# Sums, tanh and inverses in smaller pieces, with the order of work of every engine remade

**Profiler page.** The page is one execution under the profiler, slowest core; times in us unless marked ns, Lnnn a source line. Parts: engine busy times, 40 slices in busy tenths (PEclk is TensorE's granted clock), DMA queues, the critical chain, the costliest instruction groups (busy, mean ns, idle before and its releaser), DMA issues.

```text
span 216.2 us, 3471 instructions; the slowest of 8 cores (208.5 to 216.2 us)
## 1 busy us (share of the span) xinstructions
PE 191.8 (89%) x1403; PEld 93.3 (43%) x1403; DVE 108.5 (50%) x186; ACT 113.4 (52%) x162; POOL 44.4 (21%) x53
## 2 busy tenths in 40 slices
PE   6997199889999996979699999999997899999980
PEld 3584056444334433444244336444541465343430
DVE  5531834798593346777497003340344152571382
ACT  2456056436465862448388343782793059386240
POOL 2469911100000000120000000900400053232310
PEclk9999659999999999999699999999999699999997
DMA  5976000000000070007000000620080000010011
GB/s 100 265 144 221 0 3 0 3 5 1 3 3 4 15 178 0 3 6 179 15 0 0 0 3 4 148 44 3 11 198 10 0 3 2 1 24 3 0 23 23
DMA packets 8280, 8.92 MB, mean 41 GB/s; under 512 B 6152, under 2 KB 7112, under 8 KB 8264
## 3 DMA queue, kind: packets, MB, share of 16 engines
q1 hardware_dynamic: 7976, 8.42, 17.0%
q10 hardware_dynamic: 288, 0.28, 0.4%
HBM read 7.99 MB, written 0.57 MB: 40 GB/s over the span
## 4 chain that ended last, share of the span: by engine, by line
PE 53%; DVE 16%; DMA 15%; SPq 6%; issue 3%; POOL 2%; ACT 2%; DVEq 0%; ACTq 0%; POOLq 0%
PE psum L989 11%; PE psum L1001 10%; PE psum L939 9%; PE psum L928 8%; DVE mx L733 7%; DMA rden<-rec_rows 7%; DMA hid<-in_last 4%; PE psum L894 4%; SPq L303 3%; PE psum L1025 3%; POOL stat L394 2%; DMA g<-mneg 2%; PE psum L964 2%; DMA rec_rows<-rec 2%; DVE sn L754 1%
## 5 line engine op out<-in xcount | busy, mean ns | idle before, releaser
L733 DVE TENSOR_REDUCE mx<-psum 128x4 f32<-128x992 f32 x32 | 36.6, 1184 | 9.2 <-PE psum L964 9.1
L426 ACT ACTIVATE prob<-psum 124x992 f32<-124x992 f32 x32 | 30.4, 999 | 13.7 <-PE psum L939 13.4
L410 ACT ACTIVATE hid<-psum 128x992 f32<-128x992 f32 x32 | 30.2, 1003 | 6.9 <-PE psum L928 6.7
L939 PE MATMUL psum<-g,nst 64*124 64x496 f32 x128 | 31.8, 615 | 2.1 <-DMA g<-mneg 1.9
L989 PE MATMUL psum<-hid,w 128*64 128x496 f32 x128 | 29.9, 607 | 0.1
L928 PE MATMUL psum<-n2st,experts 64*128 64x496 f32 x128 | 29.7, 590 | 0.1
L1001 PE MATMUL psum<-prob,nn 124*64 124x496 f32 x128 | 28.6, 584 | 0.1
L374 POOL TENSOR_TENSOR tanh<-tanh 124x256 f32<-124x256 f32 x12 | 8.7, 726 | 76.0 <-DVE tanh L709 75.8
L394 POOL TENSOR_TENSOR stat<-stat,root 124x4 f32<-124x4 f32 x8 | 8.1, 1014 | 76.2 <-DVE stat L677 76.0
L419 ACT ACTIVATE yt<-psum,biases 128x496 f32<-128x496 f32 x16 | 10.8, 674 | 23.1 <-PE psum L989 23.1
L434 ACT ACTIVATE ut<-psum 128x496 f32<-128x496 f32 x16 | 9.4, 585 | 18.6 <-PE psum L1001 18.6
(11 more groups left out here) (107 smaller groups left out, 213.4 us busy)
## 6 DMA issues: line engine op xcount, KB each, us to landing
rden<-rec_rows SPq DMA_DIRECT2D x8, 496.0 KB, 6.3
experts<-in_experts SPq DMA_DIRECT2D x1, 516.0 KB, 7.4
hid<-in_last SPq DMA_DIRECT2D x1, 516.0 KB, 8.8
xin<-in_x SPq DMA_DIRECT2D x1, 512.0 KB, 10.1
w<-in_W2T SPq DMA_DIRECT2D x1, 512.0 KB, 6.4
out<-xt SPq DMA_DIRECT2D x8, 62.0 KB
const<-in_const SPq DMA_DIRECT2D x1, 420.0 KB, 8.7
prob<-in_maps SPq DMA_DIRECT2D x1, 384.0 KB, 6.4
```

Source lines behind the costliest of these rows:

```text
L410: nc.scalar.activation(hid[:, e, :, :], banks_of(f"l1_{e}", p)[:, :, 0:PAIR], ACT.Relu).then_inc(drained[f"l1_{e}"], 1)
L426: nc.scalar.activation(prob[0:HALF, i, :].rearrange("p (k n) -> p k n", k=2), banks_of(f"s{i}", p)[0:HALF, :, 0:PAIR], ACT.Exp, scale=ATTN ...
L733: V.tensor_reduce(to[:, :, :, b], banks_of(f"mx{i}", p)[:, :, 0:PAIR].rearrange("p r (k s) -> p r k s", k=2), AX.X, ALU.max).then_inc(drai ...
L939: last = mm(banks_of(f"s{i}", p)[0:HALF, par, 0:PAIR], nst[rows, p % 2, b, tt, 0:HALF], g[rows, p % 2, 2 * four:2 * four + 2, b * TOKENS:( ...
```

**Starting point.**

| what | value |
|---|---|
| time, median of 3 runs | 216.09 us (215.67 to 216.49) |
| time of the profiled execution | 218.03 us |
| its slowest core (core 2), first to last instruction | 216.2 us |
| the other cores | 208.5 to 214.9 us |
| TensorE busy | 191.8 us, 89% |
| ScalarE (ACT) busy | 113.4 us, 52% |
| VectorE (DVE) busy | 108.5 us, 50% |
| GpSimd (POOL) busy | 44.4 us, 21% |

**Computes.**

```python
# 1. additive attention in a window of 9; 256 - 9 + 1 = 248 tokens are left
key = einsum('nwsc,cu->nwsu', x_win, W_key); qry = einsum('nwc,cu->nwu', x_ctr, W_qry)
score = einsum('nwsu,u->nws', tanh(qry[:, :, None, :] + key + b), v)
h = einsum('nwsc,nws->nwc', x_win, softmax(score, axis=2))
# 2. attention with 8 heads of width 64 over the 248 tokens, of the layernormed h, added to h
A = softmax(einsum('bshc,bthc->bsth', q, k) * SCALE, axis=2)
h = h + einsum('bsth,bthc->bshc', A, val).reshape(B, S, H * C) @ Wout + bout
# 3. mixture of 8 experts (hidden 256), each token takes the best 2, of the layernormed h, added to h
h = h + sum_e combine[..., e] * (relu(n @ W1[e] + b1[e]) @ W2[e] + b2[e])
```

**Patch.**

`FIRST_PARTS` is 3: VectorE makes all three parts of pair 0's sums, and GpSimd starts with pair 1. GpSimd's calls are one part each, each with a signal of its own, and ScalarE takes the tanh of every pair in three parts. The inverses of a pair are spread by four DMAs instead of two: two for batch 0 of the pair, two for batch 1, each pair of DMAs with its own semaphore, so that `normalise(p, b)` waits for its own batch. The lists of all engines and the banks are new.

```diff
+FIRST_PARTS = 3
+TANH_PARTED = (0, 1, 2, 3)
...
-        rec_spread = [sem("rec_spread0"), sem("rec_spread1")]
+        rec_spread = [[sem(f"rec{slot}_spread{b}") for b in range(2)] for slot in range(2)]
...
+        def sums(p):
+
+            return PARTS * (p + 1) - FIRST_PARTS
+
+        def tanhs(p, part):
+
+            done = sum(PARTS if j in TANH_PARTED else 1 for j in range(p))
+            return done + (part + 1 if p in TANH_PARTED else 1)
...
-            def spread_inverses(p):
+            def spread_inverses(p, b):
 
                 hold(sp, rec_stored[p % 2], 16 * (p // 2 + 1))
-                for b in range(2):
-                    hold(sp, normalised[b], p - 1)
+                hold(sp, normalised[b], p - 1)
+                half = HP * TOKENS
                 for par in range(2):
-                    sp.dma_start(rden[C * par:C * par + C, p % 2, :, :, :].rearrange("p b h s -> p (b h s)"),
-                                 rec_rows[p, par:par + 1, :].broadcast_to([C, 2 * HP * TOKENS])
-                                 ).then_inc(rec_spread[p % 2], 16)
+                    sp.dma_start(rden[C * par:C * par + C, p % 2, b, :, :].rearrange("p h s -> p (h s)"),
+                                 rec_rows[p, par:par + 1, half * b:half * b + half].broadcast_to([C, half])
+                                 ).then_inc(rec_spread[p % 2][b], 16)
...
-            def query_plus_key(p):
+            def query_plus_key(p, part):
...
-                for part in range(0 if p else PARTS - 1, PARTS):
-                    last = sum_part(nc.gpsimd, p, part)
-                last.then_inc(t_summed, 1)
+                sum_part(nc.gpsimd, p, part).then_inc(t_summed, 1)
...
-                hold(act, t_summed, p - 1)
+                hold(act, t_summed, sums(p - 2))
                 if p == 2:
-                    hold(act, first_summed, PARTS - 1)
+                    hold(act, first_summed, FIRST_PARTS)
...
-                hold(dve, rec_spread[p % 2], 32 * (p // 2 + 1))
+                hold(dve, rec_spread[p % 2][b], 32 * (p // 2 + 1))
...
-            set_up(); first_sums(0); first_sums(1); set_up_maps(); set_up_products(); softmax_shift(0)
-            set_up_experts(); softmax_norm(0); softmax_shift(1); softmax_norm(1); band_weights(0); variance1(0)
+            set_up(); first_sums(0); first_sums(1); first_sums(2); set_up_maps(); softmax_shift(0)
+            softmax_norm(0); set_up_products(); band_weights(0); softmax_shift(1); softmax_norm(1)
+            set_up_experts(); variance1(0); band_weights(1); softmax_shift(2); norm1(0); softmax_norm(2)
...
-                    hold(pe, tanh_done, p + PARTS if p else r // PART + 1)
+                    hold(pe, tanh_done, tanhs(p, r // PART))
```

More of the change, by code:

```diff
@@ new lines, in _ @@
+            row_max(1, 5); row_max(1, 6); maxima(1, 0); attend_sum(0, 1); attend_sum(0, 3); h_rows(2)
+            score(1, 0); score(1, 4); score(1, 5); score(1, 1); norm1_cols(2); maxima(1, 1); attend_sum(1, 2)
+            attend_sum(1, 0); gram(2, 1); score(1, 6); score(1, 3); row_max(2, 4); score(1, 2); row_max(2, 5)
+            gram(2, 0); row_max(2, 7); score(1, 7); row_max(2, 6); row_max(2, 2); attend_sum(1, 1)
+            attend_sum(1, 3); maxima(2, 1); row_max(2, 3); row_max(2, 1); row_max(2, 0); project(0)
@@ new lines, in _ @@
+            window_sum(3); score(2, 3); score(2, 6); score(2, 2); score(2, 7); maxima(2, 0); h_rows(3)
+            h2_rows(0); h2_centred(0); attend_sum(2, 1); attend_sum(2, 3); norm1_cols(3); score(2, 0)
+            norm2_cols(0); gram(3, 0); gram(3, 1); layer1(0, 3); row_max(3, 1); layer1(0, 0); row_max(3, 6)
+            layer1(0, 2); row_max(3, 3); layer1(0, 1); layer1(0, 7); row_max(3, 4); layer1(0, 5); row_max(3, 2)
+            layer1(0, 6); gate(0); score(2, 4); row_max(3, 0); score(2, 5); row_max(3, 7); layer1(0, 4)
@@ new lines, in _ @@
+            score(2, 1); row_max(3, 5); maxima(3, 0); layer2(0, 3); layer2(0, 0); layer2(0, 2); attend_sum(2, 2)
+            layer2(0, 1); attend_sum(2, 0); project(1); maxima(3, 1); expert_rows(0, 0); h2_rows(1)
+            h2_centred(1); expert_rows(0, 1); score(3, 0); score(3, 4); score(3, 1); score(3, 7); score(3, 2)
+            score(3, 6); score(3, 3); norm2_cols(1); score(3, 5); attend_sum(3, 0); attend_sum(3, 1)
+            attend_sum(3, 2); attend_sum(3, 3); project(2); layer1(1, 1); layer1(1, 6); gate(1); layer1(1, 4)
```

178 lines of the change are left out of this document (84 added, 94 removed), and 57 rows, old and new, of the table PE_ORDER.

**Forecast.** Bounds: a chain of waits in the window stage, then TensorE's work with a few holes. Sum: 216.2 - 5.3 - 3.0 - 1.5 - 1.2 + 0.9 = 206.1, less 0.1: 206.0 us; range 201.0 to 212.5 us.

**Outcome.** The kernel now needs 6.5% less time.

The changed kernel takes 202.18 us (median of 4 runs, 201.4 to 202.73), the kernel before 216.29 us beside it. The ratio is 0.9354, with a 95% interval of 0.9305 to 0.9402: 14 us faster. The forecast was 206.0 us, with a range from 201.0 to 212.5 us. Sign and range were right; the size was not, by 4 us, most of it behind the first `gram`, and the cause given for the largest term there was right only in part.

What follows compares the result with a forecast made beforehand.

Steps and rivals of the forecast that it cites:

- the largest term there: Attention stage, 80 to 106 us: cover for pair 0's inverses lets 3.0 of 5.1 us of TensorE holes go.
- The wait for the expert weights: Window stage: `set_up_experts` moved behind pair 1's softmax, so pair 0's softmax no longer waits for `last_in`; -5.3 us.
- The two `sn`: Window stage: pair 0's two `sn` run while GpSimd sums, taking 2.67 us as before and ending at 20.9 us.
- the sum by rows: Window stage: pair 1's `sn` taken at the 0.37 us of the trace, as GpSimd was done by then.
- the sum by the rule: Window stage: by the shared-port lock pair 1's `sn` could each wait for one GpSimd sum, 3.2 us worse.
- The holes behind it: TensorE's holes after the first `gram`: -3.0 us of 5.1 at 80 to 106 us, -1.5 of 2.2 at 160 to 175 us.
- cover for pair 0's inverses: Attention stage: about 21 us of TensorE work before `project(0)` covers the 16.7 us wait for its inverses; -3.0 us.
- The clock: Whole kernel: fewer holes mean fewer clock falls; a third of the 3.5 us lost, -1.2 us.
- Three fewer warming products are worth nothing by themselves: Window stage: going from 35 to 32 warming products was given no gain or loss.
- The slower rival, the clock: Late window-stage holes lower the clock under row maxima and scores, work taking 1.77 times as long; 218.3 us, chance 0.05.
- The tail: End of the kernel: `weigh(3,3)` moved ahead of expert pair 2's sums on VectorE, delaying the last sum; +0.9 us.
- the span less 0.1 us for the median: Whole kernel: the forecast median is the summed span, 206.1 us, less 0.1 us, giving 206.0 us.

Runs made afterwards that it cites:

- the two other executions with the old start: Kernel before with only the inverses spread by batch, 211.87 us; kernel before with the changed kernel's pieces under the old lists and banks, 211.93 us.
- the moved call alone: Kernel before with only `set_up_experts` (subtraction of the expert weights) moved behind pair 1's softmax: 212.61 us, ratio 0.9857.
- all pieces and the move: Changed kernel's parts, semaphores and waits under the kernel before's lists and banks, with `set_up_experts` moved behind pair 1's softmax: 208.33 us, ratio 0.9646.

**Why the prediction was right, and by how much it was off.**

**The wait for the expert weights: right.** Predicted 5.3 us for the window stage, measured 6.3 on the profiled cores and on the median. That comparison flatters the change: against the 37.0 us of the two other executions with the old start it is 4.9 us, of which the moved call alone gives 3.0. Its steps one by one, on the profiled core: VectorE's three sums took 0.970 us each (predicted 0.975); GpSimd started pair 1 at 13.64 us (13.15); `ssum` came at 17.94 us (17.8); `sn` ended at 21.51 us (20.9). From there to the first `gram` it took 10.6 us, where I had left the 12.2 us of before and bounds from 10.5: steps that I charged at the lowered clock ran at the full one, the spreading in 0.67 us where the old chain had 1.22. But that is so on two cores of eight, 5 and 7. On the six others the clock fell at 20 to 25 us, the spreading took 1.22 to 1.23 us, and from `sn`, which ended at 19.8 to 20.6 us, to the first `gram` it took 12.0 us, my value to 0.2 us. TensorE's wait for `sn` was the same on all eight, 2.6 us; why the clock fell behind it on six cores and not on two is not shown.

**The two `sn`: right in kind, low in size.** 2.67 us predicted, 3.07 measured. The new list puts them 0.03 us behind the start of one of GpSimd's sums, which costs a full wait for the first (1.43 us) and another for the second. The run with GpSimd held shows that this is the cause. The other `sn`, `set_up_experts` and GpSimd's power in the changed kernel, in order of time:

```profile
26.35 0.37 DVE L769 TENSOR_TENSOR sn<-sexp,srec 63x72 f32<-63x72 f32 x2
...
26.64 1.22 DVE L656 TENSOR_TENSOR experts<-experts,hid 128x1032 f32<-128x1032 f32 x1
...
28.34 1.02 POOL L406 TENSOR_TENSOR stat<-stat,root 124x4 f32<-124x4 f32 x1 [3.47 <-DVE stat L692]
...
31.18 1.51 DVE L769 TENSOR_TENSOR sn<-sexp,srec 63x72 f32<-63x72 f32 x2
```

Pair 1's `sn` took 0.37 us, as the sum by rows had it and not the 3.2 us of the sum by the rule: between 24.9 and 28.3 us GpSimd waited for the sum of squares. Pair 2's took 1.51 us, beside GpSimd's sums of pair 3. That agrees with the lock of the Trainium skill, "SBUF — State Buffer", section "🔬 SBUF: two separate sides"; the rule says who waits for whom, and only the lists say whether they meet.

**The holes behind it: too small in size, and the first laid to one wait where there were four.** I let 3.0 of 5.1 us go at 80 to 106 us and 1.5 of 2.2 at 160 to 175 us. On the profiled cores 5.0 and 2.2 us went. The second hole is one wait, of the projection for `utn`, as I had it; there only the discount was wrong. The first is not. In order of time, TensorE in the kernel before, core 2:

```profile
84.84 1.90 PE L1025 MATMUL psum<-utn,o_w 128*64 128x248 f32 x16 [1.67 <-DVE utn L699]
...
92.90 0.46 PE L900 MATMUL psum<-const,n 64*128 64x64 f32 x8 [0.97 <-DVE n L683]
...
97.21 0.39 PE L894 MATMUL psum<-const,mx 128*32 128x128 f32 x2 [0.37 <-DVE nn L683]
...
104.49 1.91 PE L939 MATMUL psum<-g,nst 64*124 64x496 f32 x4 [1.93 <-DMA g<-mneg]
```

The projection's wait, to which the prediction laid the whole hole, is 1.67 of the 5.1 us (0.6 to 1.9 us on the eight cores). The largest, 1.93 us, is the scores' wait for the stores of pair 2's maxima, which the prediction does not name, and 1.34 us are waits for the layernorm's multiplications. So the step that failed is the reading of this hole: the mechanism that I gave, cover for pair 0's inverses, could give back 1.7 us and the clock behind it, and that 3.0 came nearer to the 5.0 measured was luck. What took the rest away is the lists. The stores of pair 2's maxima are issued at 83.0 and 89.4 us in the changed kernel, where both came at 100.2 us before, and no core waits for them; with the batches alone the scores still wait 1.1 to 2.2 us for them, with all pieces and the move 1.1 to 3.3 us. Which call of the lists does it no run parts.

I also put these gains down to the lists and called the batches an addition. Under the old lists the batches alone take away the wait for `utn` and 3.8 us of the rest; the lists do it without them too (rest 167.4 us). What the lists give besides is the step from 171.3 us (pieces and move) to 166.3: 5.0 us, with 1.5 us more in the window stage.

The halves land so, from issue, to be read beside the earlier trace rows:

```profile
DMA to landing us min/median/max: 3.9/4.9/6.2
```

The median is 4.9 us for half the bytes, against 6.3: 1.4 us sooner, not the 2 to 3 us of the prediction. The Trainium skill's price ("DMA: Bandwidth & Descriptors", "🔬 Anatomy of one DMA — SWDGE (gpsimd) path"), from which I had estimated 4.2 us, was nearer than the proportional 3.2, though that section is on transfers that GpSimd issues, and these stand in SyncE's queue. Under the old lists the batches were worth 3.8 us of the rest: the waits for `utn` of 2.0 to 3.8 us (2.5 in the median) and 1.1 us of TensorE's work (159.2 to 158.1 us).

**The clock: half of what it gave on the slowest core.** -1.2 us was predicted, a third of what core 2 lost; TensorE's work in the rest fell from 161.9 to 159.45 us on the slowest core. That it fell by just 1.2 us on the median core, from 159.2 to 158.0 us, is luck, as the term was read from core 2 alone. That the slowest core gains nearly 3 us more in the span than the median one was not in my sum.

**"Three fewer warming products are worth nothing by themselves": not tested as such, but the thought behind it was wrong.** I held the products for idle filling. Without 17 of them the kernel loses 6.8 us, half the whole gain. The slower rival, the clock, named a mechanism that exists with the size I gave it (1.77 times as long, measured 1.8); in the changed kernel, with products in the gaps, the fall stays short.

**The tail: right in size, wrong in cause.** From the end of the last `layer2` to VectorE's last instruction it took 212.77 - 209.5 = 3.3 us before and 196.54 - 192.55 = 4.0 us after: 0.7 us more, 0.9 predicted. But VectorE's order, which I charged, gives nothing back when it is undone, so the size is luck. The trace points to TensorE's list, ahead of VectorE: `expert_rows(3, 0)` now stands behind the last two `layer1` instead of ahead of them. VectorE waits 1.88 us for it, to 190.26 us, and has 6.3 us of work from there to its end at 196.54 us, with hardly a gap. Before, its last wait was for the last turn itself (0.63 us, to 211.15 us). No run tests this by moving that call back.

Together, in the spans (216.2 to 200.0 us, 16.2 us where 10.1 were predicted): 1.0 us more in the window stage, 2.7 us more in the two holes, 1.0 us from TensorE's small idle times at 60 to 80 and 106 to 160 us, which I had not counted, about 1.2 us more of the clock on the slowest core, and 0.2 us less of a tail; 0.6 us more idle time ahead of 60 us is made up for by 0.5 us less between 175 us and the tail. The times differ by 14 us, as the profiled executions lie 1.8 us above their spans (218.03, 201.84), and the one of before was among its slower ones. So the forecast is nearer in time than in its own working. It takes the span less 0.1 us for the median, which held only because the profiled execution of before was a slow one; the changed kernel's median lies 2.2 us above its longest span. The span was forecast at 206.1 us and is 200.0, so the sum missed by 6.1 us, of which that step hides 2.3.

**What to carry to other kernels.**

Look first for an in-order engine that waits for something only a later stage needs; moving that one call was nearly a quarter of the gain here, and it was one line. When two edits remedy the same wait, test each alone: the second is worth little once the first is in. List every wait of a hole before laying the hole to one of them, and look at more than the slowest core. And a wait on TensorE is to be priced with the clock that it costs the work behind it, here about 1.5 times its length in the median, while filling such a gap with products that nobody reads can be worth more than the work they displace.

**What the runs showed of the hardware that was not expected.**

- At the lowered clock the three kinds of product compared in the window stage took 1.8 times as long, and without products in the gaps the clock stayed at 5 or 6 tenths over five of six slices of 5.2 us.
- The same wait of 2.6 us on TensorE was followed by a fall of the clock on six cores (0.66 to 0.72 at 20 to 25 us) and not on two. Those two had theirs at 40 to 45 us (0.66 and 0.67).
- Making GpSimd wait 0.54 us saved VectorE 2.7 us: two tiny writes of 0.22 us each stood behind two sums of 1.6 us.
- The last DMA of the start landed between 19.1 and 22.1 us in programs whose loads are the same, and moved the whole window stage with it (37.0 against 38.4 us). With the wait gone the first `gram` lies within 31.2 to 32.6 us on all cores of the changed kernel.
